# Slot attention on one core: the squares' sums in another PSUM bank, the denominators ahead of the root's spread, and the last four groups' steps in three beats

## The chip, the core and the metric

The kernel runs on one core of a Trainium2 chip. Five instruction queues work side by side: TensorE (PE in the profile, with its weight loads as PEld), VectorE (DVE), ScalarE (ACT), GpSimd (POOL) and SyncE (SP, which issues transfers). Each works its own list in order, and semaphores tie them together. The metric is the device time of one execution in microseconds (us). Before the change it is 1631.98 us, the median of 3 runs (1631.72 to 1632.47).

## The reference

The input is 64 sequences of 128 tokens with 128 features, and a context of 77 rows for each. Three layers follow each other, each with a residual and a layer norm: a state-space layer, slot attention against the context, and a layer of 8 experts of which each token takes one. The change is in the slot attention and in the hand-over to the experts:

```python
for _ in range(NUM_ITERS):                       # 3
    sn = rmsnorm(slots, slot_norm_w)
    q_proj = sn @ Wq.T
    scores = jnp.einsum('bkd,bmd->bkm', q_proj, k_proj) * SCALE
    attn = jax.nn.softmax(scores, axis=-2)       # over the slots k
    attn = attn / (jnp.sum(attn, axis=-1, keepdims=True) + EPS)
    updates = jnp.einsum('bkm,bmd->bkd', attn, v_proj)
    slots = gru_cell(updates, slots, gru_wih, gru_whh, gru_bih, gru_bhh)
...
route = jax.nn.sigmoid(x @ Wr + br)
max_prob = jnp.max(route, axis=1, keepdims=True)
max_ind = jnp.argmax(route, axis=1)
```

## The kernel before, in words

The program has three stages with a barrier between them: `mamba_stage`, `slot_stage` and `expert_stage`. The 64 sequences form 16 groups of 4 (512 tokens). In the slot stage a *unit* is one iteration of one group, and there are 48 of them (N), ordered by fours of groups: iteration 0 of four groups, then iteration 1 of the same four, and so on. The loop on each engine is written out by *beats* n = 0 to 56 (`LAST = N + 9`); in beat n the engines work on parts of units n, n-1, n-2 and n-3 (and n+1), so that a unit passes through the stage over some four beats.

On TensorE a beat is, in this order: for unit n-2 the gate products `gate_hn` (bank `ps_hn`), `gate_h` and `gate_x` into `ps_r` (the r gate); `count` of a finished group, where one is due; `root_spread(n)`, which transposes the root of the mean square over the partitions into `ps_rs`; `den(n-1)`, the sums under the attention's second norm, into `ps_d`; the z gate's first product; `den_spread(n-1)`, which transposes their reciprocals; `make_u` of a finished group, where one is due; the z and new gates' products; and at last for unit n+1 `ssq`, the mean of squares into `ps_d`, and `scores`.

On VectorE a beat begins with `mean_sq(n)` (reads the mean of squares out of PSUM, line 1250), then the end of unit n-3 (`kept`, `mixed`, `new_h`), `maxima(n)` (lines 1257 to 1263, waits for `root_spread`), `denominators(n-1)` (line 1275, the reciprocal that `den_spread` waits for), `reset(n-2)` (line 1289), `weights(n-1)` (line 1283, waits for `den_spread`), steps of finished groups, `normaliser(n)` (lines 1269, 1271) and `new_in(n-2)` (line 1294). GpSimd takes the power -1/2 of the mean square in `root(n)` (line 1063), halves the state, and does steps of finished groups. ScalarE does the exponentials and the gates' tanh.

After its third iteration a group goes through residual, `make_u` (a transposing product that also gives the router's logits), `read_u`, `statistics`, `logits`, `route_tanh`, `highest` and `chosen_expert`, `count`, `ranks` and `destinations`, `labels`, and `scatter`: four indirect transfers by GpSimd into the sorted rows in DRAM. The table `ready` says in which beat a group starts, and `post(n, late)` which group has its step due `late` beats after. Groups 0 to 11 start three beats apart, so that every third beat has a `scatter` (n = 17, 20, to 47), the next one a `make_u`, and the one after a `count` with `ranks`. The last four groups (from `END` = 12) start in beats 47 to 50; their residual and most of their norm are on VectorE, their root on GpSimd (`end_root`), and their scatters come in beats 53 and 54 and, for the last two groups, at the start of the expert stage. All per-group tiles have two sets (g % 2).

The waits that the change touches are these lines:

```python
pe.wait_ge(meaned, min(n + 2, N))   # den(n): mean_sq(n+1) has left ps_d
need(pe, weighed, n - 1)            # ssq(n): weights(n-2) have left ps_d
need(pool, routed, g - 1)           # logits(g); two sets of lg
need(act, rows_done, min(g - 1, END))   # read_u(g); two sets of tok
```

## Time and profile before

| | us |
|---|---|
| median of 3 runs | 1631.98 |
| the profiled execution, its own time | 1634.47 |
| its span in the trace | 1632.6 |
| of the span, spread of the root of unit 2 to that of unit 17 | 141.12 |
| from there to that of unit 47 | 293.80 |
| from there to the experts' first product | 78.61 |

The span is what the trace holds; 1.9 us of the profiled execution's time lie around it. The three stretches in the table are cut where TensorE starts the spread of a unit's root (line 1511), once per beat. In the first stretch no group is far enough for its steps but for two at the end; in the second each period of three beats has one step of each kind; in the third no new unit starts.

### The profile page before, as it was taken

How to read it: one execution, taken by the hardware profiler on the slowest of the kernel's cores; microseconds unless marked ns; L12 is line 12 of the kernel's file. 1: busy time of each engine (PE TensorE's matmuls, PEld its weight loads, DVE VectorE, ACT ScalarE, POOL GpSimd, SP SyncE). 2: the span in 40 equal slices, each digit the busy share in tenths (PEclk: the TensorE clock that was granted, in tenths of full speed). 3: DMA queues.
4: the chain of work that ended last, by engine and by line, in shares of the span. 5: the costliest groups of instructions: out<-in, count | busy, mean ns of one | idle time of the engine just before them, and what ended most of it. 6: DMA issues, size and time to landing. Idle time of an engine off the chain costs nothing. (4 is left out here: it accounts for less than half of the span.)

```text
span 1632.6 us, 22044 instructions
## 1 busy us (share of the span) xinstructions
PE 1443.6 (88%) x6146; PEld 876.3 (54%) x6146; DVE 1272.2 (78%) x2207; ACT 1096.3 (67%) x2118; POOL 1252.6 (77%) x861
## 2 busy tenths in 40 slices
PE   4889999999999989998998699999999999529994
PEld 1333343434343434343333377778777787429993
DVE  1999999999999999999999257777777777714552
ACT  4778877887788778887786366666666666204552
POOL 1899999999999999999999334477777766434665
PEclk8999999999999999999999799999999999759997
DMA  5455455545554555455543353303418000036771
GB/s 170 147 182 177 164 183 184 176 158 180 181 178 161 178 183 180 160 187 188 175 151 124 90 190 129 138 30 135 152 42 327 14 8 12 11 111 193 210 206 38
DMA packets 126058, 236.92 MB, mean 145 GB/s; under 512 B 13490, under 2 KB 76917, under 8 KB 125952
## 3 DMA queue, kind: packets, MB, share of 16 engines
q1 hardware_dynamic: 121408, 227.21, 42.4%
q0 software_dynamic: 4544, 8.47, 1.5%
q8 instruction: 45, 0.74, 0.2%
q14 instruction: 61, 0.50, 0.1%
HBM read 180.89 MB, written 55.66 MB: 145 GB/s over the span
## 5 line engine op out<-in xcount | busy, mean ns | idle before, releaser
L388 POOL TENSOR_TENSOR hc<-state,c_rows 128x1024 f32<-128x1024 f32 x256 | 598.7, 2359 | 49.9 <-DVE state L585 40.3
L585 DVE TENSOR_TENSOR_SCAN state<-ps_da,inp 128x512 f32<-128x512 f32 x512 | 593.2, 1205 | 29.5 <-ACT ps_da L481 29.5
L704 PE MATMUL ps_y<-hc,ident 128*128 128x512 f32 x1024 | 495.1, 623 | 55.4 <-POOL hc L388 55.3
L481 ACT ACTIVATE ps_da<-dt,a_neg 128x512 f32<-128x512 f32 x512 | 345.1, 688 | 81.6 <-DVE state L585 79.1
L704 PEld LDWEIGHTS ps_y<-hc,ident 128*128 128x128 f32 x1024 | 195.6, 198 | 298.7 <-issue 214.9
L574 DVE TENSOR_TENSOR inp<-dtx,ps_b 128x1024 f32<-128x1024 f32 x192 | 230.7, 1202 | 39.2 <-POOL dtx L359 22.9
L1063 POOL TENSOR_TENSOR rs<-ms,m_half 128x4 f32<-128x4 f32 x48 | 59.2, 1232 | 136.2 <-DVE ms L1250 136.0
L371 POOL TENSOR_TENSOR inp<-dtx,b_rows 128x1024 f32<-128x1024 f32 x64 | 150.8, 2356 | 0.1
L627 PE MATMUL ps_misc<-x1T,w_conv 128*128 128x512 f32 (+3 forms) x256 | 118.4, 607 | 21.5 <-ACT x1T L414 21.5
L1180 ACT ACTIVATE ex<-sc,nmx,ctx_r 77x128 f32<-77x128 f32 x192 | 92.4, 482 | 64.9 <-DVE nmx L1263 64.9
L487 ACT COPY ps_b<-b_rows 128x512 f32<-128x512 f32 x192 | 111.1, 579 | 36.6 <-DVE inp L574 35.1
L1726 POOL DMA_INDIRECT out_x<-orow,target x78 | 76.9, 986 | 43.4 <-ACT orow L1745 23.7
L1755 ACT ACTIVATE act_h<-ps_h 128x512 f32<-128x512 f32 x78 | 46.6, 597 | 90.4 <-PE ps_h L1863 90.4
L627 PEld LDWEIGHTS ps_misc<-x1T,w_conv 128*128 128x128 f32 x256 | 49.7, 196 | 85.8 <-issue 67.1
L1257 DVE TENSOR_TENSOR sc<-sc,ps_rs 77x512 f32<-77x512 f32 x48 | 32.8, 684 | 72.8 <-PE ps_rs L1511 72.8
L1125 POOL DMA_INDIRECT sorted_x<-row,dest x56 | 59.4, 1061 | 24.8 <-POOL dest L1119 11.9
L1872 PEld LDWEIGHTS ps_yy<-w,act_h 128*128 128x128 f32 x624 | 75.6, 192 | 2.0
L1872 PE MATMUL ps_yy<-w,act_h 128*128 128x128 f32 x624 | 75.8, 275 | 0.0
L1863 PE MATMUL ps_h<-xcol,w 128*128 128x256 f32 x312 | 75.4, 385 | 0.0
L1802 DVE COPY xcol<-ps_t 128x256 f32<-128x256 f32 x39 | 16.5, 424 | 73.4 <-PE ps_t L1852 73.4
L1190 ACT ACTIVATE tr<-ps_r,bias 128x512 f32<-128x512 f32 x48 | 33.0, 687 | 49.2 <-PE ps_r L1542 49.2
L1542 PEld LDWEIGHTS ps_r<-at,vw 77*128 77x128 f32 x384 | 51.0, 193 | 23.5 <-issue 23.5
(234 smaller groups left out, 2731.5 us busy)
## 6 DMA issues: line engine op xcount, KB each, us to landing
b_rows<-bc_rows SPq DMA_DIRECT2D x128, 512.0 KB, 4.6
c_rows<-bc_rows SPq DMA_DIRECT2D x128, 512.0 KB, 3.9
sorted_x<-pad_rows SPq DMA_DIRECT2D x8, 4160.0 KB, 16.0
w<-in_L_ffn_W SPq DMA_DIRECT2D x78, 256.0 KB
vw<-vw_rows SPq DMA_DIRECT2D x16, 462.0 KB
vw_rows<-vw_out SPq DMA_DIRECT2D x16, 384.0 KB
xrow<-sorted_x SPq DMA_DIRECT2D x39, 130.0 KB, 2.3
x_tok<-in_x SPq DMA_DIRECT2D x16, 256.0 KB, 3.8
```

The costliest lines, as they stand in the source:

```text
L371: pool.tensor_tensor(inp[:, n % RING], dtx[:, par], over_c(b_rows[:, slot, n % 2]), ALU.mult).then_inc(pool_fed, 1)
L388: pool.tensor_tensor(hc[:, n % RING], state[:, n % RING], over_c(c_rows[:, slot, n % 2]), ALU.mult).then_inc(hc_ready, 1)
L481: act.activation(ps_da[u % DA_RING][:], dt[:, par, c], ACT.Exp, scale=a_neg[:, c, n:n + 1]).then_inc(da_ready, 1)
L487: act.copy(ps_b[:], b_rows[:, slot, n % 2]).then_inc(b_copied, 1)
L574: dve.tensor_tensor(inp[:, n % RING], dtx[:, par], over_c(ps_b[:]), ALU.mult).then_inc(dve_fed, 1)
L585: dve.tensor_tensor_scan(state[:, n % RING, c], ps_da[u % DA_RING][:], inp[:, n % RING, c], 0.0, ALU.mult, ALU.add).then_inc(state_ready, 1)
L627: ins = pe.matmul(blocks[:, :, s:], w_conv[:, KW - 1 - s, c * P:(c + 1) * P], x_slot(g).rearrange("p (b l) -> p b l", l=P)[:, :, 0:P - s], ...
L704: ins = pe.matmul(ps_y[:, c], ident[:], hc[:, n % RING, c], start=False, stop=n == NS - 1)
L1180: act.activation(ex[p][0:M, b * P:(b + 1) * P], sc[p][:, b * P:(b + 1) * P], ACT.Exp, bias=nmx[p][:, b:b + 1], scale=ctx_r[:, g % RING, b: ...
L1726: pool.indirect_dma_start(out_rows, bass.IndirectOffsetOnAxis(ap=target[:, buf, s:s + 1], axis=0), orow[:, buf, s], None, bounds_check=NT ...
L1863: ins = pe.matmul(ps_h[par][m][:, k * ROWS:(k + 1) * ROWS], w1[:, buf, c * P:(c + 1) * P], xcol[:, par], start=True, stop=True)
L1872: ins = pe.matmul(ps_yy[par][:, s * P:(s + 1) * P], act_h[:, par, c, s * P:(s + 1) * P], w2[:, buf, c], start=c == 0, stop=c == FC - 1)
```

## The change

The bank of the squares' sums moves from `ps_d` to `ps_r`. The r gate's product of the same beat now waits until `mean_sq(n)` has read it, `ssq(n)` waits for the r gate's reading two units back instead of for `weights`, and `den(n)` waits for `weights(n-1)` instead of for the mean square. On TensorE `den(n-1)` goes ahead of `root_spread(n)`; on VectorE `denominators(n-1)` goes ahead of `maxima(n)`, and `new_in` ahead of `normaliser`. Group 11 starts one beat earlier. The last four groups' steps have a table of their own, `end(n, late)`: residual and `make_u` in the same beat, statistics, root, logits and norm in the next, tanh, choice, count and ranks in the third, labels and scatter in the fourth; `LAST` falls by three. Per-group tiles have four sets, and waits that guarded the two sets are gone. Of the last four groups' scatters three are in the slot stage and one is in the expert stage. Line numbers after the change differ by some 5 to 27.

```diff
-        spread = 2 * (g % FOUR) if g < NG - FOUR else 0
+        spread = 2 * (g % FOUR) if g < NG - FOUR - 1 else 5 if g < NG - FOUR else 0
         ready[place_of[g, ITERS - 1] + 3 + spread] = g
-    LAST = N + 9
+    LAST = N + 6
     END = NG - FOUR
...
-    tok = [sb(f"tok{k}", [P, GB, P + NE]) for k in range(2)]
...
+    tok = [sb(f"tok{k}", [P, GB, P + NE]) for k in range(FOUR)]
...
     def post(n, late):
 
-        return ready.get(n - late)
+        g = ready.get(n - late)
+        return g if g is not None and g < END else None
+
+    def end(n, late):
+
+        g = ready.get(n - late)
+        return g if g is not None and g >= END else None
...
-            need(pool, routed, g - 1)
...
+            if g == NG - 2:
+                hold(pool, last_rows[k], 2, passed2[1])
...
             g = post(n, 0)
-            if g is not None and g < END:
+            if g is not None:
                 residual(g)
-            g = post(n, 5)
-            if g is not None and g >= END:
+            g = post(n, 6)
+            if g is not None:
+                scatter(g)
+            g = end(n, 3)
+            if g is not None:
                 labels(g) if g < NG - 2 else last_labels(g)
-            g = post(n, 6)
-            if g is not None and g < NG - 2:
-                scatter(g)
+                if g < NG - 1:
+                    scatter(g)
             g = post(n, 4)
-            if g is not None and g < END:
+            if g is not None:
                 normed(g)
             g = post(n, 2)
             if g is not None:
-                logits(g) if g < END else end_root(g)
+                logits(g)
             g = post(n, 5)
-            if g is not None and g < END:
+            if g is not None:
                 labels(g)
+            g = end(n, 1)
+            if g is not None:
+                end_root(g)
...
-            need(act, rows_done, min(g - 1, END))
-            need(act, end_rows, g - 1 - END)
+            need(act, rows_done, g - FOUR + 1)
...
+            g = end(n, 1)
+            if g is not None:
+                read_u(g, 0)
+                read_u(g, 1)
             if live(n - 2):
                 gate_hn(n - 2)
                 gate_r(n - 2)
+            g = end(n, 2)
+            if g is not None:
+                route_tanh(g)
...
-            dve.tensor_scalar_add(ms[n % 2][:], ps_d[:, 0:GB], RMS_EPS).then_inc(meaned, 1)
+            dve.tensor_scalar_add(ms[n % 2][:], ps_r[:, 0:GB], RMS_EPS).then_inc(meaned, 1)
...
+            g = end(n, 0)
+            if g is not None:
                 end_residual(g)
+            if live(n - 1):
+                denominators(n - 1)
             if live(n):
                 maxima(n)
-            if live(n - 1):
-                denominators(n - 1)
...
-            g = post(n, 3)
-            if g is not None and g >= END:
+            g = end(n, 1)
+            if g is not None:
+                statistics(g)
+                end_veps(g)
+            if live(n - 2):
+                new_in(n - 2)
+            if live(n):
+                normaliser(n)
+            g = end(n, 2)
+            if g is not None:
+                highest(g)
+                chosen_expert(g)
+            g = end(n, 1)
+            if g is not None:
                 end_scaled(g)
                 end_norm(g)
-            g = post(n, 2)
-            if g is not None and n >= N:
-                statistics(g)
-                end_veps(g)
-            if live(n):
-                normaliser(n)
-            if live(n - 2):
-                new_in(n - 2)
+            g = end(n, 2)
+            if g is not None:
+                ranks(g)
+                destinations(g)
...
-            need(pe, weighed, n - 1)
+            need(pe, r_read, n - 2)
             for b in range(GB):
-                ins = pe.matmul(ps_d[:, b:b + 1], columns(sq[n % 2], b), mean_one[:], start=True, stop=True)
+                ins = pe.matmul(ps_r[:, b:b + 1], columns(sq[n % 2], b), mean_one[:], start=True, stop=True)
             ins.then_inc(ssq_full, 1)
...
-            pe.wait_ge(meaned, min(n + 2, N))
+            need(pe, weighed, n)
...
                 gate_hn(n - 2)
+                pe.wait_ge(meaned, min(n + 1, N))
                 gate_h(n - 2, 0, ps_r, r_read)
                 gate_x(n - 2, 0, ps_r, r_full, True)
             g = post(n, 5)
             if g is not None:
                 count(g)
+            if live(n - 1):
+                den(n - 1)
             if live(n):
                 root_spread(n)
-            if live(n - 1):
-                den(n - 1)
...
+            g = end(n, 0)
+            if g is not None:
+                make_u(g, n)
+            g = end(n, 2)
+            if g is not None:
+                count(g)
...
-        for lane in range(2):
-            pool.wait_ge(last_dest[lane], 1)
-            pool.tensor_copy(dest[lane][:], dest_f[lane][:]).then_inc(last_dest[lane], 1)
-            hold(pool, last_dest[lane], 2, passed3)
-            hold(pool, last_rows[lane], 3, passed3)
-            for b in range(GB):
-                pool.indirect_dma_start(xs, bass.IndirectOffsetOnAxis(ap=dest[lane][:, b:b + 1], axis=0), row[lane][:, b, :], None).then_inc(scattered[lane], 16)
+        pool.wait_ge(last_dest[1], 1)
+        pool.tensor_copy(dest[1][:], dest_f[1][:]).then_inc(last_dest[1], 1)
+        hold(pool, last_dest[1], 2, passed3)
+        hold(pool, last_rows[1], 3, passed3)
+        for b in range(GB):
+            pool.indirect_dma_start(xs, bass.IndirectOffsetOnAxis(ap=dest[1][:, b:b + 1], axis=0), row[1][:, b, :], None).then_inc(scattered[1], 16)
```

In TensorE's list, a beat with no step of a finished group, before (`ps_hn`, `ps_r`, `ps_z`, `ps_xn` are the gates' banks, `ps_rs` the root's spread, `ps_s` the scores):

```order
L1530 MATMUL ps_hn<-h,whhT 128x512
L1534 MATMUL ps_r<-h,whhT 128x512
L1542 MATMUL ps_r<-at,vw 128x128 x4
L1511 MATMUL ps_rs<-ident,rs 77x128 x4
L1519 MATMUL ps_d<-rse,ex 128x1 x4
L1534 MATMUL ps_z<-h,whhT 128x512
L1525 MATMUL ps_d<-ident,rdn 77x128 x4
L1542 MATMUL ps_z<-at,vw 128x128 x4
L1542 MATMUL ps_xn<-at,vw 128x128 x4
L1494 MATMUL ps_d<-mean_one,sq 128x1 x4
L1503 MATMUL ps_s<-x1T,kq 77x128 x4
```

The same beat after the change:

```order
L1550 MATMUL ps_hn<-h,whhT 128x512
L1554 MATMUL ps_r<-h,whhT 128x512
L1562 MATMUL ps_r<-at,vw 128x128 x4
L1539 MATMUL ps_d<-rse,ex 128x1 x4
L1531 MATMUL ps_rs<-ident,rs 77x128 x4
L1554 MATMUL ps_z<-h,whhT 128x512
L1545 MATMUL ps_d<-ident,rdn 77x128 x4
L1562 MATMUL ps_z<-at,vw 128x128 x4
L1562 MATMUL ps_xn<-at,vw 128x128 x4
L1514 MATMUL ps_r<-mean_one,sq 128x1 x4
L1523 MATMUL ps_s<-x1T,kq 77x128 x4
```

The sums under the norm (`ps_d<-rse,ex`) stand ahead of the root's spread (`ps_rs<-ident,rs`) now, and the mean of squares goes to `ps_r`.

In VectorE's list, the greater part of a beat, from `keep`, before:

```order
L1299 SCALAR_TENSOR_TENSOR keep<-tz,half0 128x512
L1303 SCALAR_TENSOR_TENSOR mix<-tz,nn 128x512
L1310 SCALAR_TENSOR_TENSOR h4<-mix,keep 128x512
L1257 TENSOR_TENSOR sc1<-sc1,ps_rs 77x512
L1259 TENSOR_REDUCE mx1<-sc1 77x4
L1263 SCALAR_TENSOR_TENSOR nmx1<-mx1,ctx_r 77x4
L1275 RECIPROCAL rdn0<-ps_d 128x4
L1289 SCALAR_TENSOR_TENSOR rh<-tr,hnb 128x512
L1283 SCALAR_TENSOR_TENSOR at0<-ex0,rser0,ps_d 77x128 x4
L1269 RECIPROCAL rse1<-se1 77x4
L1271 TENSOR_TENSOR rser1<-rse1,ctx_r 77x4
L1294 TENSOR_TENSOR pre<-rh,ps_xn 128x512
```

And after:

```order
L1316 SCALAR_TENSOR_TENSOR keep<-tz,half0 128x512
L1320 SCALAR_TENSOR_TENSOR mix<-tz,nn 128x512
L1327 SCALAR_TENSOR_TENSOR h4<-mix,keep 128x512
L1292 RECIPROCAL rdn0<-ps_d 128x4
L1274 TENSOR_TENSOR sc1<-sc1,ps_rs 77x512
L1276 TENSOR_REDUCE mx1<-sc1 77x4
L1280 SCALAR_TENSOR_TENSOR nmx1<-mx1,ctx_r 77x4
L1306 SCALAR_TENSOR_TENSOR rh<-tr,hnb 128x512
L1300 SCALAR_TENSOR_TENSOR at0<-ex0,rser0,ps_d 77x128 x4
L1311 TENSOR_TENSOR pre<-rh,ps_xn 128x512
L1286 RECIPROCAL rse1<-se1 77x4
L1288 TENSOR_TENSOR rser1<-rse1,ctx_r 77x4
```

The reciprocal `rdn` moved from behind `nmx` to ahead of `sc`, and `pre` from the end to ahead of `rse`.

In GpSimd's list, from the scatter of group 11 on, before (`rstd2` is a group's root, `row<-top` and `row<-ids` its labels):

```order
L1125 DMA sorted_x<-row1,dest1 67584x130 x4
L1093 TENSOR_TENSOR rstd2_1<-rstd2_1,m_half 128x4
L1093 TENSOR_TENSOR rstd2_0<-rstd2_0,m_half 128x4
L1105 TENSOR_SCALAR row0<-top0 128x4
L1106 COPY row0<-ids 128x4
L1108 TENSOR_SCALAR ids<-ids 128x4
L1093 TENSOR_TENSOR rstd2_1<-rstd2_1,m_half 128x4
L1105 TENSOR_SCALAR row1<-top1 128x4
L1106 COPY row1<-ids 128x4
L1108 TENSOR_SCALAR ids<-ids 128x4
L1119 CAST dest0<-dest_f0 128x4
L1125 DMA sorted_x<-row0,dest0 67584x130 x4
```

And after:

```order
L1132 DMA sorted_x<-row1,dest1 67584x130 x4
L1098 TENSOR_TENSOR rstd2_1<-rstd2_1,m_half 128x4
L1110 TENSOR_SCALAR row0<-top0 128x4
L1111 COPY row0<-ids 128x4
L1113 TENSOR_SCALAR ids<-ids 128x4
L1124 CAST dest0<-dest_f0 128x4
L1132 DMA sorted_x<-row0,dest0 67584x130 x4
L1098 TENSOR_TENSOR rstd2_2<-rstd2_2,m_half 128x4
L1110 TENSOR_SCALAR row1<-top1 128x4
L1111 COPY row1<-ids 128x4
L1113 TENSOR_SCALAR ids<-ids 128x4
L1124 CAST dest1<-dest_f1 128x4
```

Before, three roots and two groups' labels stand between the scatters of groups 11 and 12; after, the root of group g+1 and the labels of group g stand ahead of each scatter of group g.

## Rows read from the trace of the kernel before

**Rows 1.** The waits of TensorE between 946 and 1381 us

```profile
PE ps_d L1525 <- DVE rdn L1275: 11.7, 45, 0.4
```

**Rows 2.** Busy time by stretch: us, then engine and busy time, clock, DMA share, GB/s

```profile
946.43:1087.55 141.12, 137.16 (x954) 110.40 (x953) 101.60 (x266) 94.67 (x263) 66.68 (x59) 1.00 0.35 121
1087.55:1381.35 293.80, 286.04 (x2002) 231.68 (x2001) 223.39 (x661) 187.06 (x506) 216.11 (x245) 1.00 0.26 96
1381.35:1459.96 78.61, 30.02 (x170) 24.87 (x169) 41.56 (x159) 14.04 (x33) 39.87 (x57) 0.66 0.14 43
```

**Rows 3.** Timeline of TensorE, three beats: start us, us, line, operation [idle before]

```profile
1116.82 0.60 PE L1511 MATMUL ps_rs<-ident,rs 128*77 128x128 f32 x4
1117.26 0.95 PE L1519 MATMUL ps_d<-rse,ex 78*128 78x1 f32 x8
1118.07 1.10 PE L1534 MATMUL ps_z<-h,whhT 128*128 128x512 f32 x2
1119.38 0.66 PE L1525 MATMUL ps_d<-ident,rdn 128*77 128x128 f32 x4 [0.21 <-DVE rdn L1275]
...
1123.39 1.02 PE L1530 MATMUL ps_hn<-h,whhT 128*128 128x512 f32 x2
...
1125.11 1.06 PE L1542 MATMUL ps_r<-at,vw 77*128 77x128 f32 x8
1126.06 0.66 PE L1511 MATMUL ps_rs<-ident,rs 128*77 128x128 f32 x4
...
1133.62 1.02 PE L1530 MATMUL ps_hn<-h,whhT 128*128 128x512 f32 x2
...
1136.83 0.64 PE L1511 MATMUL ps_rs<-ident,rs 128*77 128x128 f32 x4
```

**Rows 4.** Timeline of VectorE in the beat with ranks that follows

```profile
1139.21 0.17 DVE L1275 RECIPROCAL rdn<-ps_d 128x4 f32<-128x4 f32 x1
1139.30 0.66 DVE L1289 SCALAR_TENSOR_TENSOR rh<-tr,hnb 128x512 f32<-128x512 f32 x1
1140.13 1.12 DVE L1283 SCALAR_TENSOR_TENSOR at<-ex,rser,ps_d 77x128 f32<-77x128 f32 x4 [0.18 <-PE ps_d L1525]
...
1142.27 0.16 DVE L1269 RECIPROCAL rse<-se 77x4 f32<-77x4 f32 x1
...
1143.15 0.15 DVE L1250 TENSOR_SCALAR ms<-ps_d 128x4 f32<-128x4 f32 x1
```

**Rows 5.** Timeline of GpSimd in the beat with a scatter that follows

```profile
1143.39 1.42 POOL L1063 TENSOR_TENSOR rs<-ms,m_half 128x4 f32<-128x4 f32 x1 [1.83 <-DVE ms L1250]
...
1154.20 1.05 POOL L1063 TENSOR_TENSOR rs<-ms,m_half 128x4 f32<-128x4 f32 x1
```

**Rows 6.** TensorE at the end of that scatter

```profile
1155.30 0.66 PE L1511 MATMUL ps_rs<-ident,rs 128*77 128x128 f32 x4
```

**Rows 7.** Timeline of TensorE in the stage's second beat

```profile
932.59 1.14 PE L1511 MATMUL ps_rs<-ident,rs 128*77 128x128 f32 x4 [2.31 <-POOL rs L1063]
...
938.28 1.84 PE L1494 MATMUL ps_d<-mean_one,sq 128*128 128x1 f32 x8 [1.30 <-DVE at L1283]
```

**Rows 8.** SyncE's first load of sorted rows

```profile
1457.78 1.52 SPq L1686 DMA_DIRECT2D xrow<-sorted_x  x2
```

**Rows 9.** Timeline of GpSimd around the barrier between slot and expert stage

```profile
1437.00 0.20 POOL L1114 COPY row<-ids 128x4 f32<-128x4 f32 x1
...
1442.36 0.22 POOL L1711 CAST dest<-dest_f 128x4 int32<-128x4 f32 x1
...
1448.56 0.19 POOL L1711 CAST dest<-dest_f 128x4 int32<-128x4 f32 x1
```

**Rows 10.** Line 1337 on VectorE, last step of a last group's statistics

```profile
L1337 DVE TENSOR_SCALAR rstd<-mv x4: 170/170/170, 1402.1 to 1422.5; 128x4 f32<-128x4 f32 x4
```

**Rows 11.** Timeline of VectorE late in the stage, from logits to destinations

```profile
1425.67 0.23 DVE L1343 TENSOR_TENSOR lg<-tok,rstd 128x32 f32<-128x32 f32 x1
...
1428.39 0.20 DVE L1394 TENSOR_REDUCE dest_f<-place 128x4 f32<-128x32 f32 x1
```

More of the change, by code:

```diff
@@ L827, in slot_stage @@
     ids = sb("ids", [P, 2, GB])
-    tok = [sb(f"tok{k}", [P, GB, P + NE]) for k in range(2)]
-    lg = [sb(f"lg{k}", [P, GB, NE]) for k in range(2)]
-    route = [sb(f"route{k}", [P, GB, NE]) for k in range(2)]
-    top = [sb(f"top{k}", [P, GB]) for k in range(2)]
-    cand = [sb(f"cand{k}", [P, GB, NE]) for k in range(2)]
-    which = [sb(f"which{k}", [P, GB]) for k in range(2)]
-    hot = [sb(f"hot{k}", [P, NE, GB]) for k in range(2)]
-    upto = [sb(f"upto{k}", [P, NE, GB]) for k in range(2)]
-    place = [sb(f"place{k}", [P, NE, GB]) for k in range(2)]
-    stats2 = [sb(f"stats2_{k}", [P, GB, 6]) for k in range(2)]
-    mv2 = [sb(f"mv2_{k}", [P, GB, 2]) for k in range(2)]
-    rstd2 = [sb(f"rstd2_{k}", [P, GB]) for k in range(2)]
+    tok = [sb(f"tok{k}", [P, GB, P + NE]) for k in range(FOUR)]
+    lg = [sb(f"lg{k}", [P, GB, NE]) for k in range(FOUR)]
+    route = [sb(f"route{k}", [P, GB, NE]) for k in range(FOUR)]
+    top = [sb(f"top{k}", [P, GB]) for k in range(FOUR)]
+    cand = [sb(f"cand{k}", [P, GB, NE]) for k in range(FOUR)]
+    which = [sb(f"which{k}", [P, GB]) for k in range(FOUR)]
+    hot = [sb(f"hot{k}", [P, NE, GB]) for k in range(FOUR)]
+    upto = [sb(f"upto{k}", [P, NE, GB]) for k in range(FOUR)]
+    place = [sb(f"place{k}", [P, NE, GB]) for k in range(FOUR)]
+    stats2 = [sb(f"stats2_{k}", [P, GB, 6]) for k in range(FOUR)]
+    mv2 = [sb(f"mv2_{k}", [P, GB, 2]) for k in range(FOUR)]
+    rstd2 = [sb(f"rstd2_{k}", [P, GB]) for k in range(FOUR)]
     ps_s = psum("ps_s", [P, T])
@@ L1317, in statistics @@
         def statistics(g):
-            k = g % 2
+            k = g % FOUR
             dve.wait_ge(u_read, 2 * g + 2)
@@ L1412, in _ @@
             g = post(n, 2)
-            if g is not None and n < N:
+            if g is not None:
                 statistics(g)
-                if g >= END:
-                    end_veps(g)
             if live(n - 3):
```

54 lines of the change are left out of this document (24 added, 30 removed).

## The prediction

> **What bounds the kernel now.** I read the busy share by slices first: TensorE, VectorE and GpSimd are all above 70% in the slot stage, so shares alone name no bound. The waits of TensorE come next. In the 435 us from the spread of unit 2 to that of unit 47 it waits for one thing only: `den_spread` for VectorE's reciprocal `rdn`, 45 times, once per beat, 11.7 us in all [rows 1]. Then the windows: TensorE's records fill 286.04 of the 293.80 us of the regular stretch, at full clock [rows 2]. Its list is back to back but for that one wait, so a beat is as long as TensorE's list plus the wait.
>
> The timeline of three beats gives the sizes [rows 3]. A beat without a group's step, from spread to spread, is 1126.06 - 1116.82 = 9.24 us. From the z gate's first product (1118.07) to `den_spread` (1119.38) are 1.31 us; two products of that same form take 1125.11 - 1123.39 = 1.72, so one takes 0.86, and 0.45 is lost. The profile shows 0.21 as idle, since a matmul's end is drawn later than the next could start; 0.45 is what counts. Without it a plain beat is 9.24 - 0.45 - 0.06 = 8.73 (the 0.06 is explained below). `make_u` adds 7.56 - 6.57 - 0.06 = 0.93 (spread to `gate_hn`, one beat against the other), and `count` adds 3.21 - (1.72 + 0.89) = 0.60 on the way to the spread, with 0.89 for a four-batch step. One period of three beats is thus 3 x 8.73 + 0.93 + 0.60 = 27.7 of TensorE's work, against 293.80 / 10 = 29.4 now.
>
> A page of the Trainium skill speaks against this reading: Perfetto Trace Analysis, section Identifying the Most-Contended Engine, holds that matmul busy time says little of headroom and weight loading's busy share says more. Here that share is 231.68 of 293.80 us, 79% [rows 2], and by that rule TensorE would have a fifth to spare. The starts in [rows 3] disagree, since each step begins when the one before has been issued. By the rule the loop's sum below would be zero, and that outcome is among the rivals.
>
> **The change in the loop.** `den` now stands ahead of the spread, and `rdn` ahead of the scores' maxima. `den` to z product is 1118.07 - 1117.26 = 0.81, so the spread comes 0.81 later in the beat, `gate_hn` to spread 1.72 + 0.89 + 0.81 = 3.42 us. `rdn` needs only `den`, whose record takes 0.95; `den_spread` follows the start of `den` by 0.81 + 0.44 + 0.86 = 2.1 us. So the wait of 0.45 goes, and what hides `rdn` is the spread and the z product. The maxima start 0.81 later, but the exponentials that hang on them feed `den` only in the next beat.
>
> *New waits.* The r gate's product waits for `mean_sq(n)`. Behind it on TensorE stands the whole beat. VectorE is latest after a beat with ranks. There, spread to `ms` is 1143.15 - 1136.83 = 6.32 [rows 3, 4]; 0.18 of it is the wait of `at` for `den_spread`, and `rdn`, which takes 1139.30 - 1139.21 = 0.09 of the queue, leaves this piece, so 6.05 remain. `new_in` ahead of `normaliser` changes nothing in that sum. TensorE reaches `gate_hn` 6.57 - 0.81 - 0.45 = 5.31 after the spread, so `ms` starts 0.74 after `gate_hn`; GpSimd saw `ms` 0.24 after its start (1143.39) [rows 5], which I take for TensorE too: 0.98, against 0.86 when the r product could go. That is 0.1 us in one beat of three, nothing in the others. `ssq` loses a wait for `weights`, worth nothing here, since `weights` was just in time.
>
> *The next thing that is late.* GpSimd. After a beat with ranks its list runs without a gap: root, halving, residual, cast, four transfers, and only then the next root, 1154.20 + 1.05 = 1155.25 [rows 5], and TensorE's spread starts at 1155.30 [rows 6]. The spread there waited some 0.06 us, the same 0.06 as above: this chain is already level with TensorE. `ms` to that spread is 1155.30 - 1143.15 = 12.15, and the change shortens none of it, since the chain starts from `ms`. So the period has a second circle: spread of the scatter's follower to `gate_hn` of the count's beat 7.56 - 0.81 - 0.45 = 6.30; to its spread 3.21 + 0.81 = 4.02; to `ms` 6.05; to the spread again 12.15. Sum 28.5 us, more than TensorE's 27.7. I take 28.5: scatter periods gain 29.4 - 28.5 = 0.9, not 1.7.
>
> *Sums.* Stretch one: 15 beats with two `make_u` and one `count` and no scatter: 15 x 8.73 + 2 x 0.93 + 0.60 = 133.4 against 141.12, **7.7 less**. Stretch two: 285.2 against 293.80, **8.6 less**; bounds 0 (the new wait takes all) and 16.8 (GpSimd does not bind). Stage start, beats 1 and 2: the mean of squares no longer waits 1.30 for `weights` [rows 7], and `den` fits into the 2.31 that the spread waits for the root. I take **2**, bounds 0 and 3.6, the sum of both waits.
>
> **The tail.** Unit 47's spread (1381.35) to the first load of sorted rows is 1457.78 - 1381.35 = 76.4 us [rows 2, 8]. At its end two scatters stand behind the barrier: GpSimd's last label ahead of it at 1437.00, the cast behind it at 1442.36, the second cast at 1448.56, the load at 1457.78 [rows 8, 9]. A scatter costs 6.2, the last one to the load 9.2, barrier with cast 5.36. Now only one stands behind it, but three instead of two of the last four stand ahead. When do these start? The statistics of the last groups end 1402.1 to 1422.5, 6.8 us apart [rows 10]; the first of them, 20.7 after the spread, moves a beat earlier; with one pass of 6.8 as the beat's price that is about 14. Choice and ranks of that group follow on VectorE behind the next group's statistics, two passes of 6.8 later: its cast at 14 + 13.6 = 28. From then on GpSimd and VectorE wait in turn: the root of group g+2 is queued behind the scatter of group g (6.2 + 1.04 by the form of the root), and the ranks of group g+1 behind that root's logits and norm, a piece that takes 1428.39 + 0.2 - 1425.67 = 2.9 now [rows 11]. So casts come 10.1 apart: 28, 38, 48. The third scatter ends at 54, labels 0.4, barrier and cast 5.4, last scatter to the load 9.2: 69. That is **7 less** than 76.4. The experts' weights, loaded behind the barrier, lose 6 us of cover, so I take **6**; bounds 0 and 9. Four sets of buffers cost no instruction; taking out their waits is what lets groups overlap, and this is in the sum. Group 11 a beat earlier takes one residual out of one scatter beat, some 0.8 at most, left out.
>
> **Sum.** 2 + 7.7 + 8.6 + 6 = 24.3 us. The profiled execution's own time 1634.47 becomes 1610.2; it is 2.5 above the median of 1631.98, so the median becomes 1607.7, rounded to 1607.5.
>
> **Rivals.**
> - *GpSimd does not bind.* Its chain would have to shrink by 0.8, for instance if its root, 1.42 us in the scatter's beat against 1.05 after it, is freed from work beside it. Against it: the chain is gapless and starts from the same `ms`. Gain 2 + 7.7 + 16.8 + 6 = 32.5: 1599.5.
> - *The wait for `ms` takes the place of the wait for `rdn` in part.* If `ms` reaches TensorE 0.3 to 0.5 later than summed, the scatter periods gain nothing and stretch one half: 2 + 3.9 + 0 + 6 = 12: 1620. For it: `ms` misses by 0.1 already.
> - *TensorE has headroom and is not the bound.* Other engines set the beat then, and the order of its list moves no end: only start and tail gain, 8: 1624. For it: VectorE and GpSimd are busy for 223.39 and 216.11 us of the 293.80. Against it: they wait for TensorE's spread, and TensorE waits for one reciprocal only. The rule of the Trainium skill page above would make this the likely case.
> - *The reordering does nothing that shows*: tail and loop cancel, 1632.
> - *Slower:* the r product waits for `ms` in every beat. From 0.45 us per beat on it outweighs the old wait, and from 0.45 + 8/46 = 0.62 on the kernel is slower. If the product waited 1.0 in each of 46 beats, the loop would lose 46 x (1.0 - 0.45) = 25, and with 8 from start and tail the time would be 1649. Against it: in beats without ranks `ms` is further ahead, as VectorE's list is shorter by the ranks' 1142.27 - 1140.13 - 1.12 = 1.0 us.
>
> **How the numbers follow.** My forecast (1601 to 1614) 0.60; GpSimd not binding (1595 to 1601) 0.13; partial gain (1614 to 1622) 0.12; TensorE with headroom (1622 to 1628) 0.07; nothing 0.04; slower 0.04. A measurement here tells some 0.2% (3.3 us) from no change. The range 1597 to 1620 holds the forecast, most of the first rival and most of the partial gain. Faster 0.92, same 0.04, slower 0.04.
>
> **What the profile after would show.** Right: TensorE's wait for `rdn` is gone from its waits; plain beats before the first scatter are 8.7 to 8.8 apart; in scatter periods the spread waits for the root `rs` some 0.8 us once in three beats, and the period is 28.4 to 28.6; one scatter behind the barrier; the barrier 59 to 61 us after unit 47's spread. Wrong: a wait of the r product for `ms` in most beats, periods near 27.7 (GpSimd's chain shorter) or near 29.3 (the gain taken elsewhere), or a tail that is not shorter because the roots behind the scatters hold VectorE longer than summed.

## The result and the profile after

The changed kernel takes 1614.93 us (median of four runs, 1613.36 to 1616.73) against 1632.22 for the kernel before beside it: ratio 0.9893, interval 0.9881 to 0.9905. It is faster by 1.1%, 17.3 us; 24.5 were forecast. The time lies inside the range 1597 to 1620 and moved the way that was forecast; the forecast was 1.4 times the gain. A second set of runs gave 0.9910 (0.9881 to 0.9940).

The profiled execution of after has a span of 1611.6 us against 1632.6, 21.0 less. Of these, 3.6 lie ahead of the slot stage's first spread (922.25 against 925.82 us from the start), in code that the change does not touch; in a second profile of the changed kernel the same place was at 924.37. I count them as no part of the change, and the 17.4 that remain agree with the medians. Cut at the same spreads as in [rows 2]:

| from spread to spread (last: to the end) | before | after | gain | summed in the prediction |
|---|---|---|---|---|
| unit 0 to 2 | 20.61 | 16.18 | 4.4 | 2 |
| unit 2 to 17 | 141.12 | 133.55 | 7.6 | 7.7 |
| unit 17 to 47 | 293.80 | 290.18 | 3.6 | 8.6 |
| unit 47 to the end | 251.25 | 249.44 | 1.8 | 6 |

Windows of after: start and end, length in us, then busy time (instructions) of PE, PEld, DVE, ACT, POOL, then the granted clock of TensorE (PEclk), DMA share, GB/s.

```profile
929.38:938.43 9.05, 9.05 (x46) 7.81 (x46) 3.20 (x11) 6.09 (x21) 4.14 (x5) 0.66 0.41 130
938.43:1071.98 133.55, 133.55 (x955) 110.94 (x954) 101.24 (x266) 91.04 (x265) 66.19 (x60) 1.00 0.41 143
1071.98:1362.16 290.18, 284.15 (x2002) 233.24 (x2002) 221.98 (x661) 183.56 (x508) 213.65 (x245) 0.99 0.27 98
1081.79:1085.70 3.91, 3.91 (x14) 2.79 (x15) 2.95 (x7) 1.08 (x5) 3.90 (x4) 0.57 0.02 4
```

The second line answers to the first of [rows 2]: TensorE's records now fill all of it. The third answers to the second: 6 us stay open. TensorE's waits from unit 2 to unit 47 say for whom (us in all, times, the longest), where [rows 1] had one line with 45 waits for `rdn`:

```profile
PE ps_rs L1531 <- POOL rs L1069: 3.5, 9, 1.0
PE ps_r L1554 <- DVE ms L1267: 2.3, 5, 1.1
```

A regular scatter period of after, timeline; it answers to [rows 3], [rows 4], [rows 5] and [rows 6], with lines between left out. In time: the beat of `make_u` and `count`, the beat behind the ranks, and the one whose spread waits for the root.

```profile
1111.78 0.66 PE L1531 MATMUL ps_rs<-ident,rs 128*77 128x128 f32 x4 [0.26 <-POOL rs L1069]
...
1122.11 0.64 PE L1531 MATMUL ps_rs<-ident,rs 128*77 128x128 f32 x4
...
1127.93 0.72 ACT L1211 ACTIVATE nn<-pre,bih 128x512 f32<-128x512 f32 x1 [0.74 <-DVE pre L1311]
1128.10 0.15 DVE L1267 TENSOR_SCALAR ms<-ps_r 128x4 f32<-128x4 f32 x1
1128.17 0.68 DVE L1316 SCALAR_TENSOR_TENSOR keep<-tz,half 128x512 f32<-128x512 f32 x1
1128.30 1.13 PE L1554 MATMUL ps_r<-h,whhT 128*128 128x512 f32 x2
1128.33 2.02 POOL L1069 TENSOR_TENSOR rs<-ms,m_half 128x4 f32<-128x4 f32 x1 [1.55 <-DVE ms L1267]
1128.77 0.68 DVE L1320 SCALAR_TENSOR_TENSOR mix<-tz,nn 128x512 f32<-128x512 f32 x1
...
1130.30 1.54 POOL L1074 TENSOR_SCALAR half<-h 128x512 f32<-128x512 f32 x1
...
1130.97 0.64 PE L1531 MATMUL ps_rs<-ident,rs 128*77 128x128 f32 x4
...
1138.98 1.05 POOL L1069 TENSOR_TENSOR rs<-ms,m_half 128x4 f32<-128x4 f32 x1
...
1140.09 0.66 PE L1531 MATMUL ps_rs<-ident,rs 128*77 128x128 f32 x4 [0.27 <-POOL rs L1069]
```

The period is 1140.09 - 1111.78 = 28.31, in three pieces that TensorE, VectorE and GpSimd hand to each other: 10.33 to the second spread, 1128.10 - 1122.11 = 5.99 to `ms`, 11.99 to the third spread. One number in it was not foreseen: the root, 1.42 us in this beat before [rows 5], takes 2.02. (`keep` and `mix` are VectorE's first two products at the end of unit n-3; `nn` is the new gate's tanh on ScalarE, made from `pre`, which `mix` needs.)

### The profile page after: what moved, and what is told of

It is laid out like the page before. It is cut to its first block and busy times, and to the rows that moved or that the text cites. A ratio compares the mean times of both kernels' runs of the same rounds, so it can differ in the third digit from the quotient of the medians.

```text
span 1611.6 us, 22055 instructions
## 1 busy us (share of the span) xinstructions
PE 1430.3 (89%) x6146; PEld 876.3 (54%) x6146; DVE 1269.8 (79%) x2207; ACT 1088.3 (68%) x2118; POOL 1250.6 (78%) x861
## 5 line engine op out<-in xcount | busy, mean ns | idle before, releaser
L1069 POOL TENSOR_TENSOR rs<-ms,m_half 128x4 f32<-128x4 f32 x48 | 67.9, 1415 | 124.0 <-DVE ms L1267 123.8
L1889 PEld LDWEIGHTS ps_h<-xcol,w 128*128 128x128 f32 x312 | 57.5, 194 | 6.8 <-DVE xcol L1828 0.5
L355 POOL TENSOR_TENSOR dt<-relu,softp 128x1024 f32<-128x1024 f32 x16 | 37.7, 2355 | 29.6 <-ACT softp L439 29.6
```

The source lines that it names most:

```text
L1889: ins = pe.matmul(ps_h[par][m][:, k * ROWS:(k + 1) * ROWS], w1[:, buf, c * P:(c + 1) * P], xcol[:, par], start=True, stop=True)
```

## Experiments

Each stretch below is read from the run's own profile, cut as in the table above. The two halves of the change first, each alone.

**The loop's half alone.** The kernel before with these edits, in short (each step stands under its own condition in the kernel):

```diff
-            need(pe, weighed, n - 1)                      # ssq(n), into ps_d
+            need(pe, r_read, n - 2)                       # ssq(n), into ps_r
...
-            pe.wait_ge(meaned, min(n + 2, N))             # den(n)
+            need(pe, weighed, n)
...
+                pe.wait_ge(meaned, min(n + 1, N))         # ahead of the r product
...
-                root_spread(n); den(n - 1)
+                den(n - 1); root_spread(n)
...
-                maxima(n); denominators(n - 1)
+                denominators(n - 1); maxima(n)
...
-                normaliser(n); new_in(n - 2)
+                new_in(n - 2); normaliser(n)
```

> The kernel before with the loop's half of the change alone: squares' sums in the r bank with the new wait for the mean of squares, denominators ahead of the root's spread, reciprocal ahead of the maxima, the new gate's input ahead of the normaliser. The last four groups, their two sets of buffers and group 11's place stay as before. Theory: nearly all of the 17 us comes from the loop. Spread of unit 0 to spread of unit 47 takes 438 to 440 us (455.5 before, 439.9 in the changed kernel), unit 47's spread to the end 251 as before; time 1615 to 1617. If moving group 11 is what lengthens the last beats, the five beats ahead of unit 47's spread take 47.5 to 48.5 here (49.85 in the changed kernel). Rival, the tail brings its 6 us and the loop about 11: 1621.

Measured: 1612.16, ratio 0.9877 (0.9861 to 0.9894). Unit 0 to 47 takes 437.81, the five beats ahead of unit 47 take 48.15, the end 249.04. The time and the loop came out a little below what was expected. The loop's half brings all of the gain. Its loop is 2.1 us shorter than that of the whole change (439.92); in time the two can't be told apart, since the intervals overlap.

**The tail's half alone.** The changed kernel with the edits above taken back.

> The changed kernel with the loop's half undone: squares' sums in the denominators' bank, denominators behind the root's spread, maxima ahead of the reciprocal, the normaliser ahead of the new gate's input. The last four groups' three beats, four sets of buffers and group 11 a beat earlier stay. Theory: unit 47's spread to the end takes 249 to 250 (251.3 before), the loop's last beats lose up to 1 of it; time 1630 to 1632, no difference that shows. Rival, the tail is worth the 6 us that were summed and something in the changed loop hides it: 1626.

Measured: 1632.50, ratio 0.9996 (0.9986 to 1.0005): nothing. Its profile shows the end 3.0 us shorter (248.25), and 1.6 lost from unit 17 to 47 (295.36). Only 1.9 of the 3.0 lie ahead of the experts' first product, where the change is (76.7 us from unit 47's spread to it against 78.6); what follows is the same code and took 171.4 to 173.1 us in the profiles of this case. The rival's 6 us are not there.

**The order alone taken back.** `den` stands behind the spread and the reciprocal behind the maxima again; the squares' sums stay in the r bank, `new_in` stays ahead of `normaliser`, and the tail stays changed.

> The changed kernel with the order undone alone: denominators behind the root's spread on TensorE and the reciprocal behind the maxima on VectorE, as before; the squares' sums stay in the r bank and the tail stays changed. Theory: the order is what hides the reciprocal. TensorE waits for it again once per beat, plain beats are 9.15 to 9.25, scatter periods 29.0 to 29.5, spread of unit 0 to that of unit 47 takes 451 to 455; time 1628 to 1631. Rival, the bank brings the gain (no wait of the squares' sums for the attention's weights): plain beats 8.7 to 8.9 and 1615 to 1619.

Measured: 1633.36, ratio 1.0007 (0.9998 to 1.0017); plain beats of 9.18 and unit 0 to 47 in 458.90, more than the theory's 451 to 455. The waits of TensorE in its loop, then `nn` and the root of a beat behind the ranks:

```profile
PE ps_d L1545 <- DVE rdn L1292: 12.8, 45, 0.9
PE ps_rs L1531 <- POOL rs L1069: 2.3, 5, 1.2
```

```profile
1141.36 0.72 ACT L1211 ACTIVATE nn<-pre,bih 128x512 f32<-128x512 f32 x1 [1.07 <-DVE pre L1311]
...
1141.75 2.02 POOL L1069 TENSOR_TENSOR rs<-ms,m_half 128x4 f32<-128x4 f32 x1 [1.81 <-DVE ms L1267]
```

The old wait is back in every beat. The order of `den` and of the reciprocal is what gains, 19 us of the loop. What stays of the loop's half, the bank with its new wait and `new_in` ahead of `normaliser`, costs 3.4 against the tail's half alone (455.49). Which of the two costs it is not separated. The long root does not come from the order of `den`: it takes 2.02 here too, with `new_in` ahead and `nn` early, and 1.42 in the tail's half alone, where `normaliser` stands ahead again (and the old bank is back):

```profile
1139.13 1.42 POOL L1069 TENSOR_TENSOR rs<-ms,m_half 128x4 f32<-128x4 f32 x1 [1.83 <-DVE ms L1267]
```

Since an order moved 19 us, TensorE's list with its wait is what bounds the beats without a scatter, and the rival by which it had headroom falls. Its weight loads fill 110.94 of 133.55 us in the stretch where its records leave no gap, 83%. By the rule of the Trainium skill (Perfetto Trace Analysis, Identifying the Most-Contended Engine) a sixth would be free there. The trace does not agree: these beats are 8.71 us long in every profile with the new order.

**Group 11 back in its beat.**

```diff
-        spread = 2 * (g % FOUR) if g < NG - FOUR - 1 else 5 if g < NG - FOUR else 0
+        spread = 2 * (g % FOUR) if g < NG - FOUR else 0
```

> The changed kernel with group 11 where it was before (its steps a beat later than in the change). Theory: in the changed kernel group 11's statistics and group 10's choice of expert fall in one beat on VectorE, the mean of squares comes 1.06 us late for TensorE there and the beats are 10.4 and 10.7. Apart again, the five beats ahead of unit 47's spread take 47.5 to 48.5 instead of 49.85, and the barrier comes later after that spread by 1 to 3 us than the 61.9 of the changed kernel, since group 11's scatter is one beat later in the tail; time 1613 to 1617. Rival, the late beats are slow for another reason (GpSimd's root takes 2.0 us there): 49.5 or more.

Measured: 1618.51, ratio 0.9906 (0.9888 to 0.9924). The five beats take 48.17 instead of 49.85, as summed; the barrier is at 67.1 us after unit 47's spread instead of 61.9, later by 5.2 where 1 to 3 were expected, and the end takes 254.10. So the move costs 1.7 in the loop and gives 4.7 in the tail. The time of 1618.51 lies above the 1613 to 1617 expected; its ratio can't be told from that of the change (0.9893 and 0.9910), so the net 3.0 stand on the profiles. Where the 1.7 arise, in after:

```profile
1339.79 0.86 DVE L1338 BATCH_NORM_STATS2 stats<-tok 128x6 f32<-128x128 f32 x4
...
1347.06 0.17 DVE L1377 TENSOR_REDUCE top<-route 128x4 f32<-128x32 f32 x1
...
1349.76 0.15 DVE L1267 TENSOR_SCALAR ms<-ps_r 128x4 f32<-128x4 f32 x1
...
1349.96 1.12 PE L1554 MATMUL ps_r<-h,whhT 128*128 128x512 f32 x2 [1.06 <-DVE ms L1267]
```

Statistics of group 11 (from 1339.79) and choice of group 10 (from 1347.06) stand between the mean of squares at 1339.71 and the one at 1349.76, and TensorE's r product waits 1.06 for the second.

**GpSimd relieved, the tail relieved, and both**, beside the changed kernel. The residual goes to VectorE (`loop_residual` is `end_residual` for groups 0 to 11); the roots of groups 14 and 15 go between the transfers. In short:

```diff
-                residual(g)                          # GpSimd, ahead of the scatter
+                loop_residual(g)                     # VectorE, ahead of denominators
...
             for b in range(GB):                      # scatter(g) of groups 12 and 13
                 pool.indirect_dma_start(...)
+                if b == (1 if g == END else 0):
+                    end_root(g + 2)
```

> The changed kernel as it is, beside the next three on one chip, so that they can be compared with it and its ratio to the kernel before stands on more runs. 1613 to 1617, ratio 0.988 to 0.991.

> The changed kernel with one step taken from GpSimd: the residual of groups 0 to 11, 1.3 us ahead of the scatter's transfers, is computed by VectorE in the same beat, ahead of the reciprocal that waits 0.97 us for TensorE there. Theory: GpSimd's circle (10.33 + 5.99 + 11.99 = 28.31 us in a regular scatter period) falls to 27.0, and TensorE's list binds: 3 x 8.71 + 0.93 + 0.67 + 0.15 for the r product's wait = 27.9. The spread's waits for the root go, also the 0.96 ahead of unit 18, and with it the stretch at half clock behind that wait (12.01 us beat). 17 to 18 takes 8.9, 18 to 21 28.0, 21 to 42 196 to 198 (200.5), spread of unit 0 to that of 47 434 to 436 (439.9); 4 to 6 us less than the changed kernel. Rival, the 0.69 us on VectorE makes the mean of squares late and gives the gain back: periods of 28.3, the same time as the changed kernel. Second rival for the half clock, it does not come from the wait: the beat of 12.0 stays.

> The changed kernel with the roots of groups 14 and 15 queued inside the scatters of groups 12 and 13 (behind the second and the first transfer) instead of behind the fourth. Theory: in the tail VectorE waits 1.63 and 3.83 us for those roots; both waits fall below 0.5, the casts of groups 13 and 14 come 38 to 39 and 45 to 46.5 us after unit 47's spread (40.0 and 50.2), the barrier at 57 to 58.5 (61.9), the load of sorted rows at 68 to 69.5 (73.0); 3 to 5 us less than the changed kernel. Rival, the tail's end is set by the weights' loads and not by the casts: first product of the experts still 77 after the spread and no gain.

> The changed kernel with both: residual on VectorE and the two roots inside the scatters. Theory: the gains add, 8 to 10 us less than the changed kernel, 1605 to 1607. Rival, they meet in the last beats, where group 11's statistics and group 10's choice already fill VectorE: the five beats ahead of unit 47's spread stay at 49.8 and the gain is 6 or less.

Measured:

| kernel | median | ratio to before | 17 to 18 | 18 to 21 | 21 to 42 | 0 to 47 | 47 to end |
|---|---|---|---|---|---|---|---|
| after again | 1615.80 | 0.9910 (0.9881 to 0.9940) | 9.81 | 30.00 | 200.54 | 440.11 | 249.22 |
| residual on VectorE | 1609.52 | 0.9869 (0.9839 to 0.9898) | 8.84 | 28.13 | 197.98 | 434.09 | 249.22 |
| roots inside | 1609.74 | 0.9873 (0.9844 to 0.9901) | 9.81 | 28.57 | 200.68 | 440.15 | 244.93 |
| both | 1605.53 | 0.9839 (0.9806 to 0.9872) | 8.84 | 28.12 | 198.03 | 434.10 | 245.03 |

GpSimd was the bound of the scatter periods: with 1.3 us less on its list every wait of TensorE for the root is gone, and one line is left among TensorE's waits in the loop of the run with the residual on VectorE:

```profile
PE ps_r L1559 <- DVE ms L1264: 2.4, 5, 1.1
```

In the tail of after VectorE waited for roots behind scatters (lines of the waits, then of the timeline; the last two are the load of sorted rows and the experts' first product):

```profile
DVE lg L1359 <- POOL rstd L1098: 6.0, 3, 3.8
```

```profile
1398.02 1.07 POOL L1098 TENSOR_TENSOR rstd<-rstd,m_half 128x4 f32<-128x4 f32 x1
...
1402.19 0.19 POOL L1124 CAST dest<-dest_f 128x4 int32<-128x4 f32 x1 [2.37 <-DVE dest_f L1408]
...
1408.22 1.05 POOL L1098 TENSOR_TENSOR rstd<-rstd,m_half 128x4 f32<-128x4 f32 x1
...
1412.37 0.19 POOL L1124 CAST dest<-dest_f 128x4 int32<-128x4 f32 x1 [2.78 <-DVE dest_f L1408]
...
1424.05 0.10 POOL L1733 MEMSET m_half<- 128x4 f32 x1 [5.25 <-POOLq L1609]
...
1435.19 3.81 SPq L1713 DMA_DIRECT2D xrow<-sorted_x  x4
...
1439.40 1.12 PE L1878 MATMUL ps_t<-ident,xrow 128*128 128x128 f32 x4 [23.80 <-DMA xrow<-sorted_x]
```

With the roots inside, that wait is 0.5 us in all, the casts of groups 13 and 14 come at 39.1 and 46.5 us after unit 47's spread (40.0 and 50.2 in after) and the barrier at 58.1:

```profile
1398.07 1.04 POOL L1098 TENSOR_TENSOR rstd<-rstd,m_half 128x4 f32<-128x4 f32 x1 [0.27 <-issue]
...
1402.78 0.19 POOL L1124 CAST dest<-dest_f 128x4 int32<-128x4 f32 x1 [0.36 <-DVE dest_f L1412]
...
1404.98 1.07 POOL L1098 TENSOR_TENSOR rstd<-rstd,m_half 128x4 f32<-128x4 f32 x1
...
1410.14 0.18 POOL L1124 CAST dest<-dest_f 128x4 int32<-128x4 f32 x1
...
1421.76 0.10 POOL L1737 MEMSET m_half<- 128x4 f32 x1 [5.25 <-POOLq L1613]
```

Both gains add, as forecast: 6.0 in the loop and 4.2 in the tail, 10 us under the changed kernel.

**The mean of squares ahead of the normaliser.** In short:

```diff
-                mean_sq(n)            # at the head of the beat
...
+                mean_sq(n + 1)        # behind new_in(n - 2)
                 normaliser(n)
```

> The changed kernel with the mean of squares of the next unit ahead of the normaliser's two instructions on VectorE instead of behind them; nothing else differs. Theory: the r product waits for the mean of squares by 0.05 + 0.10 us in the beat after the ranks (8.86 us against 8.71), and GpSimd's circle starts from it. The mean comes 0.29 earlier: that beat falls to 8.71, the circle to 10.33 + 5.70 + 11.99 = 28.0 us per scatter period, the waits of 0.5 and 1.05 in the last beats by 0.3 each; spread of unit 0 to that of 47 takes 436.5 to 437.5 (439.9), 2 to 3 us less than the changed kernel. Rival, the 0.15 us are not the mean's doing but lie in TensorE's queue: the beat stays at 8.86 and the period at 28.3.

Measured: 1603.36, ratio 0.9818 (0.9802 to 0.9834). The direction was right and the size far off: unit 0 to 47 takes 429.34, 10.6 less than after, against 2 to 3.4 expected. A regular period is 27.84: 10.33 + 5.71 + 11.80. The mean came 0.28 earlier as summed, but something else happened with it: the root was short. Two runs take the two apart. (The end is 2.3 shorter than in after, too; no run shows why.) They leave the mean where after has it and put copies of 128x4 behind it, into tiles that nobody reads:

```diff
             mean_sq(n)
+            for k in range(2):        # second run: range(4)
+                dve.tensor_copy(spacer[k][:], m_half[:])
```

> The changed kernel with two small copies (128x4, into tiles that nobody reads) on VectorE between the mean of squares and what follows it, the keep product or the statistics; the mean itself stays behind the normaliser, as late as in the changed kernel. It separates the two things that moving the mean did at once: it came 0.29 earlier, and GpSimd's root, which starts 0.23 behind the mean, began ahead of the keep product instead of 0.16 behind its start (root 1.04 us instead of 2.02 in the beat after ranks). Theory, the root's length is the larger part: roots fall to 1.04 in most beats though VectorE has 0.3 us more to do per beat, the wait ahead of unit 18 falls from 0.96 to below 0.4 and 18 to 21 takes 28.1 to 28.5 (30.0), 21 to 42 takes 198 to 200 (200.5); spread of unit 0 to that of 47 takes 436 to 438.5 (440), 1 to 4 us less than the changed kernel. Rival, the earlier mean was all of it: the roots' length stays or does not matter, VectorE's 0.3 us per beat are lost, 440 to 445.

> As the run with two small copies behind the mean of squares, but with four: two moved the start of VectorE's keep product only to the start of GpSimd's root (1131.00 and 1131.02), and the root still took 2.16. Four move it some 0.15 behind the root's start. Theory, order of start decides: a root that starts ahead of the keep product takes 1.04 in the beat after ranks, as with the mean moved (1126.77 against 1126.91); GpSimd's chain gets some 0.5 to 1.0 shorter there and the spread's waits for the root nearly go, though the mean comes no earlier and VectorE has 0.3 us more per beat than with two copies. Spread of unit 0 to that of 47: 437 to 443, by what VectorE loses in the beats with a choice of expert. Rival, the root is long because VectorE is busy beside it, whatever starts first: it stays at 2.0 and the time is 2 to 4 us above that with two copies.

Two copies: 1618.49, ratio 0.9910 (0.9893 to 0.9928), unit 0 to 47 in 442.96. The loop is in the range of the rival, 440 to 445, and 3 us longer than in after. But the run does not test the theory: two copies were too few, since the keep product still began 0.02 ahead of the root, and the root stayed long:

```profile
1131.00 0.68 DVE L1317 SCALAR_TENSOR_TENSOR keep<-tz,half 128x512 f32<-128x512 f32 x1
...
1131.02 2.16 POOL L1070 TENSOR_TENSOR rs<-ms,m_half 128x4 f32<-128x4 f32 x1 [1.55 <-DVE ms L1268]
```

Four copies: 1608.82, ratio 0.9867 (0.9849 to 0.9884), unit 0 to 47 in 433.35, where 437 to 443 were expected. Work that is of no use makes the loop 6.6 us shorter than in after:

```profile
1127.69 0.15 DVE L1268 TENSOR_SCALAR ms<-ps_r 128x4 f32<-128x4 f32 x1
1127.76 0.38 DVE L1428 COPY spacer<-m_half 128x4 f32<-128x4 f32 x4
...
1127.92 1.04 POOL L1070 TENSOR_TENSOR rs<-ms,m_half 128x4 f32<-128x4 f32 x1 [1.56 <-DVE ms L1268]
1128.05 0.68 DVE L1317 SCALAR_TENSOR_TENSOR keep<-tz,half 128x512 f32<-128x512 f32 x1
```

The roots between 946 and 1360 us as one group (busy us, then the mean in ns), of after and then of the run with four copies:

```profile
L1069 POOL TENSOR_TENSOR rs<-ms,m_half 128x4 f32<-128x4 f32 x44 | 63.3, 1439 | 107.3 <-DVE ms L1267 107.0
```

```profile
L1070 POOL TENSOR_TENSOR rs<-ms,m_half 128x4 f32<-128x4 f32 x45 | 49.0, 1089 | 117.3 <-DVE ms L1268 117.0
```

The order of two starts decides: a root that begins up to 0.2 us behind the start of the keep product takes 1.4 to 2.2 us, one that begins ahead of it 1.04. The rival (long because VectorE is busy beside it) falls, since VectorE runs the same products beside the root in this run.

**The three together**: residual on VectorE, roots inside the scatters, mean ahead of the normaliser.

> The changed kernel with the residual of groups 0 to 11 on VectorE, the roots of groups 14 and 15 inside the scatters of 12 and 13, and the mean of squares ahead of the normaliser. Theory: with GpSimd's circle and the r product's wait out of the way TensorE's list alone is left, 27.7 to 27.8 us per scatter period (28.05 with the first two); spread of unit 0 to that of 47 takes 431 to 432.5 (434.1), time 1602 to 1604. Rival, the beats of new contexts and the last ones hold VectorE as before: 433.5 or more and no gain over the two.

Measured: 1598.69, ratio 0.9798 (0.9776 to 0.9820), the fastest of all and 3 us below the 1602 to 1604 expected: unit 0 to 47 in 428.66 (431 to 432.5), regular periods of 27.74, the end in 243.28. Its window from unit 17 to 47:

```profile
1072.61:1351.92 279.31, 278.57 (x2003) 232.45 (x2002) 230.25 (x671) 182.61 (x508) 202.70 (x236) 1.00 0.28 101
```

TensorE's list fills all but 0.7 us of it. Over the mean's move alone the other two add little in the loop, since the mean's move had already left TensorE only 0.5 us of waits for the root; the 3.7 in the tail stay.

## Why the prediction was right, and where its sizes were off

**The loop's mechanism was right.** The wait for `rdn` is gone, plain beats are 8.71 (8.73 summed), stretch one gained 7.6 (7.7). The r product's new wait costs 8.86 - 8.71 = 0.15 in the beat behind the ranks (0.1 summed). The second circle was named and sized: 28.31 against 28.5, and piece by piece 10.33, 5.99, 11.99 against 10.32, 6.05, 12.15. The run with the residual on VectorE shows that it binds. (One reading was too broad: GpSimd is above 70% busy in the regular stretch alone; from unit 2 to 17 it is busy for 66.68 of 141.12 us [rows 2]. Nothing in the sum hangs on it.)

**Stretch two: 8.6 summed, 3.6 measured.** The step that failed is the sentence that the change shortens none of the chain from `ms` "since the chain starts from `ms`": it took the length of each piece of the chain as fixed. What changed the root was a step that the prediction put at nothing: "`new_in` ahead of `normaliser` changes nothing in that sum". That holds for the sum of which it speaks, spread to `ms` (5.99 against 6.05), but not for GpSimd. In both kernels the root begins 0.16 behind the keep product. With `new_in` ahead, `pre` and ScalarE's `nn` are ready earlier: `nn` ends 0.20 ahead of the end of the keep product (1127.93 + 0.72 against 1128.17 + 0.68), where it ended 0.08 behind it before. The mix product follows without a gap, and the root grew from 1.42 to 2.02. The same beat before, around the root of [rows 5]:

```profile
1143.23 0.68 DVE L1299 SCALAR_TENSOR_TENSOR keep<-tz,half 128x512 f32<-128x512 f32 x1
1143.27 0.72 ACT L1199 ACTIVATE nn<-pre,bih 128x512 f32<-128x512 f32 x1 [1.36 <-DVE pre L1294]
...
1144.03 0.69 DVE L1303 SCALAR_TENSOR_TENSOR mix<-tz,nn 128x512 f32<-128x512 f32 x1
```

```profile
1144.76 2.05 POOL L1068 TENSOR_SCALAR half<-h 128x512 f32<-128x512 f32 x1
```

In a regular period the halving behind the root shrank from 2.05 to 1.54 and the last transfer's issue from 1.20 to 0.96, and the sum came out right by that (11.99 against 12.15): luck, since none of the three was foreseen.

It did not come out right elsewhere. Against 28.52 / 3 for each beat, the excess is 1.8 from unit 17 to 21, 0.9 from 21 to 42 and 2.3 from 42 to 47, together 5.0. At the first scatter the last transfer grew as well (from 0.96 to 1.38), so `ms` to spread took 12.69 instead of 12.15 and the spread waited 0.96:

```profile
1079.28 1.38 POOL L1132 DMA_INDIRECT sorted_x<-row,dest  x1 [0.31 <-issue]
```

Behind that wait TensorE's granted clock fell, and the beat took 12.01 where later ones of its kind take 10.33 (last section): 1.7 of the 1.8. Of the last 2.3, 1.7 are group 11's (next paragraph). The other 1.5 lie in beats with new contexts and in the last ones and are not taken apart. Four useless copies that change who starts first take 6.6 off the stretch: with short roots the wait and the slow beat behind it go, and some of the loss in the last beats too. That settles the root as the cause of most of what is not group 11's. The rival in which GpSimd does not bind had named the root as the thing that would have to be freed; it gave 277 for the stretch, and the kernel that frees it and relieves GpSimd has 279.31.

**Group 11: "some 0.8 at most, left out" as a gain; it cost 1.7.** I looked at GpSimd's residual and not at VectorE, where its statistics and the choice of group 10 now stand between two means of squares. What it gave, 4.7, it gave in the tail, and there the sum did not name it.

**The tail: 6 summed, 1.8 measured.** Casts were summed at 28, 38 and 48 after unit 47's spread; they came at 29.3, 40.0 and 50.2, so the wait of VectorE for the roots was seen in kind and 2 us too short. The cast behind the barrier came at 62.4 (59.8), the load 10.6 behind it (9.2), at 73.0 instead of 69: 3.4 less than [rows 8], not 7. From the load to the first product it is 4.2 instead of 2.2, with a DMA share of 0.86 against 0.23: the weights that had lost their cover cost 2 here, not 1 (0.6 to 2.1 in the other profiles with the new tail). And what the tail did gain comes with the loop's half alone: with the old tail the first product comes 76.4 us after unit 47's spread, with the new one 77.2 (78.6 before). Net of the 1.7 that group 11 costs in the loop, the tail's half brings nothing here; it pays only with the roots inside the scatters (244.93).

**The start: 2 summed, 4.4 measured.** Both waits of [rows 7] are gone, which is my upper bound of 3.6, and a new one of 0.94 stands ahead of `den` (for `rse`). The rest goes with TensorE's clock. The granted clock is 0.50, the lower of its two levels (1.2 of 2.4 GHz), from unit 0's spread on for 13 us after and for 20 us before; the beat ahead of unit 2 has 0.66 in 9.05 us, against 0.52 in 13.84 us before. Not all of it is the change's: the piece took 19.02 in the other profile with the old loop, and 16.1 to 17.7 in those of the new order, whose slowest (the roots inside, a beat of 10.54 us) has no gap in TensorE's list either.

## What to carry to other kernels

Where an engine's list is back to back but for one short wait per beat, moving an independent step between request and answer is worth that wait times the beats, and this can be summed to 0.1 us a beat from the trace; then look at once for the circle that is next, through whatever engines it goes. A step that is moved also changes which instructions of VectorE and GpSimd start side by side, even where its own engine loses nothing by it, so look for instructions of GpSimd that take different times in different beats and read what VectorE had begun just before. Costs that are left out as small because one engine gains from them should be read on all engines of that beat.

## What the runs showed of the hardware

The root is a GpSimd instruction of 128x4. In the 14 profiles 74 roots began ahead of VectorE's keep product and took 1.02 to 1.06 us, though `keep` and often `mix` ran beside them. 261 began up to 0.17 behind its start. All of these ended 0.88 to 0.91 behind the end of a VectorE product: 144 behind that of `keep`, 1.40 to 1.58 long, and 117 behind that of `mix`, 2.00 to 2.17 long. Four that began later in `keep` (0.26 to 0.60 behind its start) took 1.05 to 1.32.

Which product a root waits for is not told by the gap between the two alone: in after at 1040.49 `mix` follows `keep` without one, and the root took 1.53. It went with `nn`: in the 117, `nn` had ended 0.18 us or more ahead of the end of `keep`; in the 144 it ended 0.12 ahead of it or later. Why an early `nn` should matter to GpSimd no run shows.

Beside `stats`, which reads one tile, the root took 1.04 though it began 0.16 behind it (after: 1118.60 and 1118.76). The Trainium skill (SBUF — State Buffer, Who interferes with whom) says that a VectorE instruction with two inputs in SBUF contends with a GpSimd instruction that reads SBUF, and that issue order decides who is blocked. For the root the trace agrees. The section calls it an exclusive lock. That VectorE is held up for the whole of a root the trace does not show: the keep product took its usual 0.68 behind one (0.66 to 0.74).

Behind the wait of 0.96 us ahead of unit 18 the granted clock fell to 0.50, the lower level: it is 0.57 over the 3.91 us of the window above, and the beat took 12.01 us where later ones of its kind take 10.33. Of after:

```profile
1081.79 0.67 PE L1531 MATMUL ps_rs<-ident,rs 128*77 128x128 f32 x4 [0.96 <-POOL rs L1069]
1082.29 1.88 PE L1554 MATMUL ps_z<-h,whhT 128*128 128x512 f32 x2
```

Both profiles of after and those of the loop's half alone, of group 11 back and of two copies have this beat of 12.01. Ahead of unit 42 two copies has one more, 12.00 behind a wait of 0.91, and the run with `den` behind the spread one of 12.36 behind 1.23. In that of the roots inside the scatters a wait of 0.95 ahead of unit 18 is followed by a beat of 10.59 at full clock, and a wait of 1.06 at 1349.96 in after by none at a lower clock. What decides it stays open; each such beat behind unit 2 came behind a wait of 0.91 or more, and with the residual on VectorE, where the wait ahead of unit 18 is gone, the beat is 10.46.
